# Forward substitution of the first sequence's 32x32 blocks on VectorE instead of GpSimd, in a two-layer delta-rule and expert kernel

## The edit

For sequence 0 the two fills of `spare` and the 62 operations of the substitution are issued by VectorE, after `norm_rows` of the next sequence and ahead of sequence 0's first taps (`more(FIR_EARLY)`). GpSimd leaves out `solve(0)` and goes on to `vk_of(0)`. The operations, their shapes, operands and semaphore counts are the same. Sequences 1 to 7 are solved on GpSimd as before.

```diff
+            def solve_first():
+                nc.vector.memset(spare[:, 0:512], 0.0).then_inc(solved, 1)
+                dve.wait_ge(solved, 1)
+                for half in range(2):
+                    nc.vector.memset(spare[64 * half:64 * half + 64, half:512:34], 1.0).then_inc(solved, 1)
+                dve.wait_ge(Yp_in, 32)
+                for k in range(31):
+                    c, r = k // 2 + 1, 31 - k
+                    m = prod[:, 0:c * r].rearrange("p (c i) -> p c i", c=c)
+                    dve.wait_ge(solved, 3 + 2 * k)
+                    nc.vector.tensor_tensor(m, spread(Yp[:, k + 1:32, k], 1, c), spread(Tp[:, 0:c, k], 2, r), ALU.mult).then_inc(solved, 1)
+                    dve.wait_ge(solved, 4 + 2 * k)
+                    nc.vector.tensor_tensor(Tp[:, 0:c, k + 1:32], Tp[:, 0:c, k + 1:32], m, ALU.add).then_inc(solved, 1)
...
                 if d is not None:
                     scan(d, 3)
+                if b == 0:
+                    solve_first()
                 more(FIR_EARLY)
...
             def main(b, d, e, nxt):          # GpSimd
-                if b is not None:
+                if b:
                     solve(b)
+                if b is not None:
                     vk_of(b)
```

More of the change, by code:

```diff
@@ L731, in main @@
             def main(b, d, e, nxt):
+                if b:
+                    solve(b)
                 if b is not None:
-                    solve(b)
                     vk_of(b)
```

## The program it belongs to

```python
n = l // chunk                                  # chunk = 32
att = jnp.where(tri, 0.0, -(kb @ jnp.swapaxes(k, -1, -2)))
for i in range(1, chunk):
    upd = jnp.einsum('bhnj,bhnjk->bhnk', att[..., i, :], att)
    att = att.at[..., i, :i].add(upd[..., :i])
att = att + jnp.eye(chunk, dtype=att.dtype)
u = att @ v
w = att @ kb
# then a scan over the chunks, two causal filters of 3 and 31 taps on v,
# a gated mix, a norm and an output product;
# layer 0's experts, layer 1's attention and layer 1's MLP follow
```

## Baseline

| measure | before |
| --- | --- |
| time, median of 3 runs | 1946.99 us (1945.18 to 1948.05) |
| profiled execution, span of its page | 1945.2 us (lowest of the three runs: 1945.18 us) |
| PE busy over the span | 1674.0 us (86%) |
| DVE busy over the span | 982.2 us (50%) |
| POOL busy over the span | 760.6 us (39%) |
| 60 to 90 us: busy PE / DVE / POOL, granted PE clock | 9.77 / 21.31 / 20.46 us, 0.61 |
| 90 to 120 us: busy PE / DVE / POOL, granted PE clock | 5.17 / 0.00 / 18.96 us, 0.50 |
| 120 to 150 us: busy PE / DVE / POOL, granted PE clock | 24.65 / 22.55 / 13.54 us, 0.93 |
| 150 to 180 us: busy PE / DVE / POOL, granted PE clock | 27.19 / 29.23 / 18.46 us, 0.98 |

### Its profile

The page is one execution under the profiler, slowest core; times in us unless marked ns, Lnnn a source line. Parts: engine busy times, 40 slices in busy tenths (PEclk is TensorE's granted clock), DMA queues, the critical chain, the costliest instruction groups (busy, mean ns, idle before and its releaser), DMA issues. The chain is left out here.

```text
span 1945.2 us, 22843 instructions
## 1 busy us (share of the span) xinstructions
PE 1674.0 (86%) x8588; PEld 1121.7 (58%) x8588; DVE 982.2 (50%) x2206; ACT 545.7 (28%) x1180; POOL 760.6 (39%) x948
## 2 busy tenths in 40 slices
PE   4358899898989888977449999999995999999997
PEld 2245666566565656565327666677763566666664
DVE  3438798979898897875541110111102433344322
ACT  3242525353442526121211111111111322222221
POOL 1656667575757584831132333343212110111100
PEclk9579899999999897969669999999997999999999
DMA  3010111111111110100422233333211000000000
GB/s 107 17 23 17 23 49 23 28 44 28 44 28 44 28 33 2 50 22 22 141 86 46 55 83 80 84 87 75 30 17 41 1 22 22 22 23 22 12 1 22
DMA packets 108318, 77.99 MB, mean 40 GB/s; under 512 B 57384, under 2 KB 101424, under 8 KB 108208
## 3 DMA queue, kind: packets, MB, share of 16 engines
q1 hardware_dynamic: 95920, 59.74, 10.8%
q0 software_dynamic: 12288, 16.79, 5.0%
HBM read 51.34 MB, written 25.17 MB: 39 GB/s over the span
## 5 line engine op out<-in xcount | busy, mean ns | idle before, releaser
L383 DVE SCALAR_TENSOR_TENSOR a_firT<-a_v_ch,a_fir_lw,a_firT 128x511 f32<-128x511 f32 (+14 forms) x480 | 342.5, 778 | 0.0
L1530 DVE TENSOR_SCALAR ex_y<-ps,gT 128x256 f32<-128x256 f32 x64 | 31.0, 484 | 409.6 <-PE ps L1485 409.6
L1485 PE MATMUL ps<-ex_w,ex_hT 128*128 128x256 f32 x1024 | 223.5, 379 | 0.0
L1474 PE MATMUL ps<-ex_xT,ex_w 128*128 128x512 f32 x512 | 222.6, 595 | 0.0
L1440 POOL DMA_INDIRECT acc_dram<-ex_y,idxT x64 | 100.0, 1562 | 294.4 <-DVE ex_y L1530 294.4
L1485 PEld LDWEIGHTS ps<-ex_w,ex_hT 128*128 128x128 f32 x1024 | 194.0, 190 | 29.5 <-issue 3.8
L1512 ACT ACTIVATE ex_hT<-ps 128x512 f32<-128x512 f32 x128 | 76.4, 597 | 368.8 <-PE ps L1474 368.8
L1474 PEld LDWEIGHTS ps<-ex_xT,ex_w 128*128 128x128 f32 x512 | 97.9, 191 | 120.0 <-issue 119.6
L693 POOL TENSOR_TENSOR a_prod<-a_Yp,a_spare 128x126 f32<-128x126 f32 (+22 forms) x248 | 152.7, 616 | 26.3 <-DMA a_Yp<-y_dram 6.7
L1087 PE MATMUL ps<-a_firT,a_w_f 128*128 128x512 f32 x256 | 130.2, 633 | 18.7 <-DVE a_firT L383 18.7
L695 POOL TENSOR_TENSOR a_spare<-a_spare,a_prod 128x126 f32<-128x126 f32 (+22 forms) x248 | 133.1, 537 | 19.4
(11 more groups left out here) (275 smaller groups left out, 2955.5 us busy)
## 6 DMA issues: line engine op xcount, KB each, us to landing
ex_w<-in_L_ffn_w SPq DMA_DIRECT2D x16, 1024.0 KB, 8.5
a_xa<-in_L_attn_hidden_states SPq DMA_DIRECT2D x8, 512.0 KB, 4.1
a_xr<-in_L_attn_hidden_states SPq DMA_DIRECT2D x8, 512.0 KB, 4.6
a_Yp<-y_dram SPq DMA_DIRECT2D x16, 256.0 KB, 3.8
acc_dram<-a_xr SPq DMA_DIRECT2D x8, 512.0 KB, 4.4
xn_dram<-a_gxn SPq DMA_DIRECT2D x8, 512.0 KB, 3.2
l_xw<-acc_dram SPq DMA_DIRECT2D x8, 512.0 KB, 3.9
out<-l_xw SPq DMA_DIRECT2D x8, 512.0 KB, 2.9
```

The costliest lines, as they stand in the source:

```text
L383: nc.vector.scalar_tensor_tensor(out[:, kind, c, s:], v, w[:, c, n - 1 - s:n - s], out[:, kind, c, s:], ALU.mult, ALU.add).then_inc(fir_st ...
L1474: ins = nc.tensor.matmul(ps[:, n % 4, :], w1[j][:, c, f * P:(f + 1) * P], xT[j][:, c, half * 512:(half + 1) * 512], start=c == 0, stop=c = ...
L1485: ins = nc.tensor.matmul(dn_slot(n), hT[half][:, f, (n % 4) * CAP:(n % 4 + 1) * CAP], w2[j][:, f, :], start=f == 0, stop=f == FB - 1)
```

## Forecast, written ahead of the run

One chain was taken to bound the stretch: blocks land, substitution, store, reload, z32 on PE. Substitution ending 19.8 us earlier, less 1.3 us lost on DVE, gave 18.5 us and 1928.5 us, range 1924 to 1935.

## On the chip

The edit saved 0.78% of the run time.

| measure | before | after |
| --- | --- | --- |
| time, median | 1946.72 us (4 runs, 1945.18 to 1948.05) | 1930.70 us (4 runs, 1928.89 to 1933.67) |
| ratio after / before | | 0.9922, 95% interval 0.9905 to 0.9939 |
| span of the profiled execution | 1945.2 us | 1931.9 us (its time: 1933.67 us) |
| DVE busy / POOL busy over the span | 982.2 / 760.6 us | 1001.1 / 726.7 us |

The kernel became 16.0 us faster by the medians; the ratio stands for 15.2 us, with an interval from 11.9 to 18.5 us. The profiled execution of after is the longest of its four.

What follows compares the result with a forecast made beforehand.

Steps and rivals of the forecast that it cites:

- The wait: Behind sequence 0's substitution: PE waits 38.1 us and DVE 38.9 us, so nearly everything from z32 on moves with its end.
- The size: Substitution on DVE: 62 operations, 5,712 columns, 17.9 us instead of 37.8; it ends at 87.4 us, 19.8 us earlier.
- What is given back: DVE's twenty taps and two convolutions now follow the substitution, until 105.2 us; wanted at 102.5, up to 2.7 late, 1.3 lost.
- The sum: Whole program: 19.8 us from the earlier substitution end minus 1.3 us lost on DVE, a gain of 18.5 us.
- The way to a slower end: Substitution operations on DVE cost 0.6 us each through strided, repeated operands; it ends at 106.7 us, the time is 1949 us.

## Looking back

### Why the prediction was nearly right, and which of its terms were off

The change made the kernel faster because the substitution of sequence 0 is what TensorE and VectorE wait for in that stretch, and it fell from 37.7 to 20.0 us. Two parts of about equal size make that up. With the substitution left on GpSimd and VectorE's taps merely held back until it had ended, it took 28.4 us: 9.3 us came from the order, as GpSimd's first product no longer stood for 9.57 us beside the taps and took 0.25 us. The other 8.5 us came from the engine: the 62 operations add up to 5.8 us less on VectorE, and the pauses between them to 2.7 us less.

- **The wait: TensorE and VectorE wait for the substitution, so nearly everything behind it moves with its end.** Right. The start of z32, TensorE's first step on the substituted blocks, moved by 18.0 us, from 114.83 to 96.86. 17.5 us of it were there 26 us later, at t64, the last product that joins the blocks, and 17.1 us still near 500 us of the span. Two kernels that ended the substitution at other times bear it out. With VectorE's taps held back and the substitution on GpSimd it ended at 97.11 us instead of 107.22, and the program gained 11.5 us (6.6 to 16.2). With it on VectorE behind the taps it ended at 102.51 us, and the gain was 5.9 us (2.0 to 9.8).
- **The size: 62 operations at 0.20 us and 1.0 ns for each column are 17.9 us.** This is the term that was mis-sized: they took 20.0 us. The 31 sums did cost 1.0 ns for each column (0.19 us at 30 columns, 0.29 at 126). The 31 products cost 1.8 ns (0.20 us at 30, 0.37 at 126), since they read a column of the block with a step of 32 elements; the tap that the rate was taken from reads neighbouring columns. With the blocks copied transposed, so that the products read neighbouring columns too, the products took 1.7 us less together, and the 62 operations 17.9 us. The Trainium skill (SBUF — State Buffer, the section "Door 1: The DMA port swizzle") says that accesses which go to a new 16-byte line each time pay for it. The trace agrees: 0.37 against 0.29 us. The other 0.35 us are one sum that took 0.54 us beside an operation of GpSimd. The working itself is loose in two places: 5,712 columns at 1.0 ns are 5.7 us and not 5.5, and the tap's 0.67 us for 510 columns give 1.0 ns only when the 0.16 us of a small operation are first taken off.
- **What is given back: VectorE's taps and convolutions end at 105.2 us, up to 2.7 us late, and 1.3 us are lost.** The end was right in kind: the convolutions of k ended at 105.92 us. The loss was not there. VectorE came to the convolution of q about 1.2 us late and still had a pause of 4.45 us before that of v. Of the 0.5 us between z32 (18.0) and t64 (17.5), 0.4 went into the eight projection matmuls behind z32, which took 5.46 us instead of 5.06. In their first 3.3 us the granted clock was 0.50, which is TensorE's lower level of 1.2 GHz, instead of 0.58, and one more weight load took 0.34 us instead of 0.22.
- **The sum, 18.5 us.** At t64 it was 17.5. The two comparisons of the whole program, before against the change, give 15.2 us (11.9 to 18.5) and 19.7 us (14.2 to 25.2); 17.5 lies in both intervals, and 18.5 at the edge of the first. The single executions scatter more than the terms above are in doubt: two profiles of the changed kernel lay 0.4 us apart at the first t64 and 9.9 us apart at the experts' first product. A profile pair taken alone (1945.2 and 1931.9 us) would have suggested a gain of 13.3 us and a loss behind 500 us; no run shows that this loss belongs to the change, and none rules it out.
- **The way to a slower end, operations of 0.6 us.** Not met: the longest product took 0.39 us, and the longest operation was the one sum of 0.54 us.

The order matters as much as the engine. With the substitution on VectorE but behind its taps, z32 came at 110.21 us, 13.3 us later than with the substitution ahead of them.

### What to carry to other kernels

Where one engine waits for a chain of small dependent operations, look at the first of them for a duration that its size can't explain, and at what the other engine runs beside it: here about half of the gain (9.3 of the 17.7 us by which the substitution got shorter) was to be had by reordering alone. Take the rate of an operation from a row with the same steps in its operands, not just with the same count of columns. Before explaining a late loss between two profiles, profile the same kernel twice and pair its instructions.

### What the runs showed of the hardware

GpSimd's operation on SBUF can stand through a whole run of VectorE's operations on SBUF. Before, sequence 0's product of 31 columns was on record from 69.48 to 79.05 us while fourteen taps ran back to back until 78.94; with the taps held back the same product took 0.25 us. It need not stand so long. In the same kernel the first product of each of the next six sequences also started beside taps, and it took 0.63 to 0.76 us. For sequence 1:

```profile
159.87 2.65 DVE L383 SCALAR_TENSOR_TENSOR a_firT<-a_v_ch,a_fir_lw,a_firT 128x492 f32<-128x492 f32 x4
...
161.24 0.76 POOL L693 TENSOR_TENSOR a_prod<-a_Yp,a_spare 128x31 f32<-128x31 f32 x1 [0.67 <-DMA a_Yp<-y_dram]
```

The Trainium skill (SBUF — State Buffer, "Who interferes with whom" and "SBUF: two separate sides") says that a VectorE instruction with two SBUF inputs contends with a GpSimd instruction that reads SBUF, and that whichever starts second is blocked until the first has finished. The trace agrees that they contend, and the 0.63 to 0.76 us fit a block by one tap of 0.66 us. The 9.57 us do not: there the block lasted through all fourteen taps, and why it did so only there stays open.

It also goes the other way. In the changed kernel GpSimd forms `vk` beside VectorE's normalized rows; in the kernel in which the taps wait for GpSimd's substitution, it does not. VectorE's four rows, first in the changed kernel and then in the other:

```profile
65.46 2.49 DVE L356 TENSOR_SCALAR a_xn<-a_xa,a_mean,a_rstd 128x256 f32<-128x256 f32 x4 [1.18 <-POOL a_rstd L685]
```

```profile
64.70 1.49 DVE L356 TENSOR_SCALAR a_xn<-a_xa,a_mean,a_rstd 128x256 f32<-128x256 f32 x4 [1.18 <-POOL a_rstd L669]
```

The microsecond costs nothing in the changed kernel, since VectorE then still waits 0.61 us for the blocks. In that second kernel `vk` runs beside the first taps instead, and there a pair of taps took 2.11 us where it takes 1.40.
